# A warm-up on zeros from VectorE, a delta product over 128 rows, and the first weight product ahead of the first x A tiles

### What is the reference?

```python
delta = lora_B @ lora_A * 0.5                        # 512x512, rank 64
norm  = (weight + delta) / exp(scale_log)            # groups of 128
w_q   = codebook_level(norm) * exp(scale_log)        # 8 levels, 7 cuts
y     = x @ (w_q + delta).T
x     = x + attention(y @ Wqkv + bqkv) @ Wo + bo
w     = ffn_scale * (qweight - zero_point)           # 512x512, int32 in
base  = x @ W.T                                      # MoE base
hl    = x @ [A, Wr].T                                # expert rank and gate logits
moe   = base + 2 * gated(hl) @ B                     # top 2 of 8 experts
out   = x + moe @ w.T + ffn_bias
```

### Which lines change?

The idle work of TensorE becomes fp32 products of a block of zeros, which VectorE writes at the start, in place of transposes of the identity that GpSimd builds; 7 of them stand ahead of the delta and 4 behind it (13 and 3 before). VectorE also zeroes the lower 64 rows of the two low-rank factors, and the delta product runs over 128 rows. In the load queue `q0` and `moe0` stand ahead of `hlT` and `x0`. VectorE prepares the first quarter of `w` ahead of the scaling of the condition weight, and TensorE runs `G_first` ahead of `x_hl(0, 4)`.

```diff
-    WARM_UP = 13
-    FILL = 3
+    WARM_UP = 7
+    FILL = 4
...
+        blank = sb("blank", [P, P])
...
             load("cond_w0", cond_n[:, 0:2, :], cond_w[:, 0:2, :])
+            load_proj_weights(0)
             load("hlT", hlT[:, :, :], hl_t)
             load("x0", xT[:, 0, :, :], x_t[0])
-            load_proj_weights(0)
             load_proj_weights(1)
...
+            dve.memset(blank[:, :], 0.0).then_inc(blank_ready, 1)
+            dve.memset(lora[RANK:P, :, :], 0.0).then_inc(lora_rows_ready, 1)
             dve.wait_ge(loaded["small"], 16)
...
             w_delta_first()
+            w_full(0)
             dve.wait_ge(wd_ready, 1)
             dve.wait_ge(inv_scale_ready, 1)
             dve.tensor_tensor(blocks(0), blocks(0), inv_scale[:, 0:GROUPS // 2].unsqueeze(2).to_broadcast(
                 [P, GROUPS // 2, P]), ALU.mult).then_inc(norm_first_ready, 1)
-            w_full(0)
             pick(0, 0)
...
-            pe.wait_ge(ident_ready, 1)
+            pe.wait_ge(blank_ready, 1)
             def idle_turns(n):
                 for _ in range(n):
-                    pe.transpose(psum[6][:, 0:P], ident[:, :], ident[:, :])
+                    pe.matmul(psum[6][:, 0:P], blank[:, :], blank[:, :], start=True, stop=True)
...
             pe.wait_ge(loaded["lora_a"], 16)
+            pe.wait_ge(lora_rows_ready, 1)
             for o in range(CT):
-                pe.matmul(psum[o][:, :], lora[0:RANK, 0, o * P:(o + 1) * P], lora[0:RANK, 1, :], start=True, stop=True)\
+                pe.matmul(psum[o][:, :], lora[:, 0, o * P:(o + 1) * P], lora[:, 1, :], start=True, stop=True)\
                   .then_inc(delta_done, 1)
...
+            G_first()
             pe.wait_ge(loaded["hlT"], 16)
             x_hl(0, 4)
-            G_first()
             G_product(1)
...
+            pe.wait_ge(ident_ready, 1)
+
             def v_rows(h, bank):
```

More of the change, by code:

```diff
@@ L226, in block_kernel @@
         ghT_hi_ready = sem("ghT_hi_ready")
+        blank_ready = sem("blank_ready")
         dve_step = sem("dve_step")
@@ L260, in block_kernel @@
         ones_ready = sem("ones_ready")
+        lora_rows_ready = sem("lora_rows_ready")
         y_bias_ready = sem("y_bias_ready")
```

### What did one profiled run look like?

One profiled execution on the slowest core, in us unless ns is written; L12 is line 12 of the kernel. 1 busy time (PEld: TensorE's weight loads), 2 busy tenths in 40 slices (PEclk: granted clock), 3 DMA queues, 4 the chain that ended last, 5 costly groups with the idle time before them and its releaser, 6 DMA issues.

```text
span 105.9 us, 1445 instructions
## 1 busy us (share of the span) xinstructions
PE 100.9 (95%) x507; PEld 83.1 (79%) x507; DVE 67.8 (64%) x162; ACT 52.1 (49%) x92; POOL 31.8 (30%) x40
## 2 busy tenths in 40 slices
PE   4999999999999999999999999999999999999980
PEld 4746658889788899899888787888898888888750
DVE  0279799979999999625999753004946802572441
ACT  4067898999989942844222139272037204002000
POOL 4000146799809580299000047400000400000000
PEclk9999999999999999999999999999999999999999
DMA  1899999970000000000000000000000640000083
GB/s 43 171 365 303 413 398 406 408 288 0 0 3 0 0 0 0 3 6 0 0 0 0 0 0 0 0 0 6 0 0 0 228 168 0 6 0 0 3 297 99
DMA packets 4471, 9.57 MB, mean 90 GB/s; under 512 B 752, under 2 KB 1008, under 8 KB 4464
## 3 DMA queue, kind: packets, MB, share of 16 engines
q1 hardware_dynamic: 4384, 9.35, 24.8%
q10 hardware_dynamic: 80, 0.13, 0.3%
HBM read 7.38 MB, written 2.10 MB: 90 GB/s over the span
## 4 chain that ended last, share of the span: by engine, by line
PE 85%; DMA 6%; DVE 2%; SPq 2%; ACT 1%; issue 1%; DVEq 1%
PE psum L858 19%; PE psum L856 19%; PE psum L857 19%; PE psum L881 7%; DMA xT<-in_x_t 6%; PE psum L891 3%; PE psum L906 3%; PE psum L897 3%; PE psum L901 3%; PE psum L1004 2%; SPq L279 2%; PE psum L1025 2%; PE psum L1019 2%; ACT moe L459 1%; PE psum L1011 1%; PE psum L922 1%
## 5 line engine op out<-in xcount | busy, mean ns | idle before, releaser
L658 DVE COPY_PREDICATED cond_work<-cond_work,psum 128x1024 f32<-128x1024 int32 x10 | 13.7, 1369 | 1.1 <-ACT cond_work L360 0.7
L856 PE MATMUL psum<-G_hi,xT_hi 128*128 128x512 f32 x32 | 12.7, 398 | 0.0
L858 PE MATMUL psum<-G_hi,xT_lo 128*128 128x512 f32 x32 | 12.5, 390 | 0.0
L857 PE MATMUL psum<-G_lo,xT_hi 128*128 128x512 f32 x32 | 12.5, 390 | 0.0
L360 ACT ACTIVATE cond_work<-cond_n,cut_bias 128x1024 f32<-128x1024 f32 x10 | 11.3, 1144 | 0.6 <-DVE cond_n L695 0.6
L575 POOL TENSOR_TENSOR hl<-hl,hl_bias 128x272 f32<-128x272 f32 (+2 forms) x4 | 3.1, 774 | 26.3 <-ACT hl L371 14.5
L520 POOL TENSOR_TENSOR xT_lo<-xT,xT_hi 128x1024 fp32r<-128x1024 f32 x4 | 9.6, 2406 | 3.2 <-DVE cond_work L664 3.2
L856 PE MATMUL psum<-xT_hi,split_b_hi 128*128 128x512 f32 x24 | 9.6, 402 | 0.0
L858 PE MATMUL psum<-xT_hi,split_b_lo 128*128 128x512 f32 x24 | 9.4, 392 | 0.0
L857 PE MATMUL psum<-xT_lo,split_b_hi 128*128 128x512 f32 x24 | 9.4, 390 | 0.0
L881 PE MATMUL psum<-hlT,xT 128*128 128x136 f32 x64 | 8.4, 281 | 0.2 <-DMA xT<-in_x_t 0.2
(11 more groups left out here) (165 smaller groups left out, 235.0 us busy)
## 6 DMA issues: line engine op xcount, KB each, us to landing
out<-cond_work SPq DMA_DIRECT2D x7, 256.0 KB, 2.1
cond_n<-in_cond_w SPq DMA_DIRECT2D x2, 512.0 KB, 6.3
xT<-in_x_t SPq DMA_DIRECT2D x2, 512.0 KB, 7.4
q_i<-in_q_t SPq DMA_DIRECT2D x4, 256.0 KB, 7.0
moe<-in_moe_w SPq DMA_DIRECT2D x4, 256.0 KB, 7.2
xT<-in_x_t SPq DMA_DIRECT2D x1, 1024.0 KB, 12.3
wqkv_n<-in_wqkv SPq DMA_DIRECT2D x1, 768.0 KB, 10.2
hlT<-in_hl_t SPq DMA_DIRECT2D x1, 272.0 KB, 5.5
```

What stands on the lines that cost most here:

```text
L658: dve.copy_predicated(half(level, h), beyond[n % len(beyond)].bitcast(I32), psum[EARLY][:, j + 1:j + 2].to_broadcast([P, 2 * C])).then_inc ...
L856: pe.matmul(out_ap, l_hi, r_hi, start=first, stop=False)
L857: pe.matmul(out_ap, l_hi, r_lo, start=False, stop=False)
L858: return pe.matmul(out_ap, l_lo, r_hi, start=False, stop=last)
```

### How long did it take before?

| | before |
|---|---|
| three timed executions | 113.09, 107.88, 113.08 us |
| the profiled execution, its own time | 107.96 us |
| its span in the trace | 105.9 us |
| TensorE busy | 100.9 us (95%) |
| VectorE, ScalarE, GpSimd busy | 67.8, 52.1, 31.8 us |
| granted TensorE clock over the span | 1.00 in every stretch |
| bytes read | 7.38 MB |

### What was expected?

TensorE was taken to set the end, 85% of the chain being its own work. Starting 0.2 us later there, with VectorE's 0.55 us in slack, gave 108.1 against 107.96 us profiled; predicted 108.2 us, range 107.4 to 110.8.

### Faster or slower?

| | before | after |
|---|---|---|
| timed executions of each kernel | 17 | 17 |
| median | 111.68 us | 109.04 us |
| shortest, longest | 107.72, 113.09 us | 108.11, 111.37 us |
| the profiled execution, its own time | 107.96 us | 109.05 us |
| its span | 105.9 us | 106.9 us |

Ten of the 17 executions of the kernel before took 111.6 us or more and one of the 17 of the changed kernel took 111.37 us; the ratio leaves these out, and so the median falls although the ratio says 0.8% slower. The 0.0083 are about 0.9 us of 108, and the two traces differ by as much: 1.09 us in own time, 1.0 us in span.

What follows compares the result with a forecast made beforehand.

Steps and rivals of the forecast that it cites:

- the start of the weight product: TensorE's G_first, ahead of the x tiles: begins near 9.5 us, after VectorE writes the first quarter of w from 8.89 us.
- The term of 0.2 us: Sum on TensorE after G_first (3.60 us) and x tiles (2.09 us) swap: 0.2 us later.
- The delta "takes 4.12 us": Low-rank delta product on TensorE: still starts when its factors land, at 4.49 us, and takes 4.12 us.
- the predicted cost of 0 to 2 us: Delta on TensorE: its 128 rows raise the clock within the delta at latest, costing 0 to 2 us.
- The shift of VectorE "on an engine with slack": VectorE's scaling and the picks behind it shift 0.55 us, on an engine with slack.
- The executions of 113 us: Two executions out of three, untraced, at 113 us: what the change can move; most should come out at 108 to 110.
- The predicted mechanism: TensorE staying at 1.2 GHz through the delta would cost another 4.12 us, most of the missing 5.2.
- Its estimate that work over 64 rows does not raise the clock: Old delta over 64 rows on TensorE: does not raise the clock when the warm-up just failed to.
- 0.5 on faster: Whole kernel: chance 0.5 of being faster by over 2%, set against the median of 113.08 us.

### Why was the prediction wrong?

**The main cause.** The changed kernel is 0.8% slower (1.0083, interval [1.0052, 1.0114]) mainly because the first weight product of TensorE (`G_first`) now stands ahead of the x A tiles and waits for loads that land later than theirs. The x tiles needed their load, which landed at 9.16 us, and started at 9.30. The weight product needs q0 (landed at 9.57), VectorE's `w_full(0)` (to 10.15) and moe0 (landed at 10.2), and started at 10.30 us. The last of these is moe0, here by a narrow margin. With q0 and moe0 issued by ScalarE the product started at 9.78 us, and without the four idle products behind the delta (the fill) at 10.38 us, each time 0.1 us behind the landing of moe0 (9.7 and 10.3), while VectorE was done at 9.42 and 9.5. The products behind it, for the other three quarters of `G` (`G_product`), began 1.01 us later in the changed kernel (15.83 instead of 14.82 us), and what followed stayed about 1.0 us late.

With load order, `w_full(0)` and the weight product put back, and the new warm-up kept, the ratio was 1.0025, interval [0.9983, 1.0067]: about 0.6 of the 0.9 us are the order's, 0.59 us in the traces. That interval still overlaps the one of the whole change by a little; with the fill left out as well, over 12 executions, it was 1.0029, [1.0001, 1.0057]. The new order alone, with the old warm-up, gave 1.0048, [0.9978, 1.0118], over three executions, which decides nothing. The two parts do not simply add. In the changed kernel TensorE stood idle for 0.42 us ahead of the weight product, so there its wait alone sets the 1.0 us. With the order put back the delta and the fill kept TensorE busy until 9.9 us, which is the other 0.42 us. In time the new warm-up's part is 0.0025, and 0.0029 with the fill left out, near the edge of what the runs resolve; what makes it up is not shown, since without the fill the traced chain was that of the kernel before.

**The step that failed: the start of the weight product.** The prediction let VectorE write the first quarter of w at 8.89 us and the product begin near 9.5, and so summed to 0.2 us. It gave q0 and moe0 no landing times. Moved ahead of 784 KB (hlT and x0) and issued 1.18 us earlier, both landed only 0.5 us earlier: q0 at 9.57 us, so that VectorE could not start at 8.89, and moe0 at 10.2. The term of 0.2 us measured 1.0. That the median of 109.04 us lies between the predicted 107.4 and 110.8 us does not bear the sum out.

**The delta "takes 4.12 us".** It took 4.75 us in the changed kernel, where TensorE then stood idle for 0.42 us, so this cost nothing there. The first weight loads of the delta came 0.86 us apart, those behind them 0.43. With the new warm-up the delta took 3.96 to 4.83 us in five other traces: the predicted cost of 0 to 2 us for the clock to rise within the delta was 0 to 0.9 us beside the shortest.

**The shift of VectorE "on an engine with slack".** The scaling moved not 0.55 but 1.16 us (8.89 to 10.05). In the changed kernel the slack just held: `split_b_hi`, the end of VectorE's and ScalarE's chain, was ready at 14.93 us, and the products that read it started at 15.58. With the weight product run on zeros, so that it waited for no load and started at 9.14 us, that chain became the next limit (TensorE waited until 14.77 us for `split_b_hi`) and the ratio fell only to 1.0055, [1.0025, 1.0086]. With q0 and moe0 issued by ScalarE and `w_full(0)` still further ahead it was 1.0147, [1.0120, 1.0173].

**The executions of 113 us.** The predicted mechanism, a spell at the lower level of the clock through the delta, is borne out by one trace. It is of an execution of 111.68 us of the kernel with the new order and the old warm-up; none of 113 us was traced. It shows the delta at 7.19 us instead of 4.12, the fill at 0.91 instead of 0.55 and the weight product at 4.47 instead of 3.60: 4.3 us, where that execution stood 4.02 us above the same kernel's shortest (111.68 against 107.66). The prediction put 4.12 us on the delta alone; it was 3.07. Its estimate that work over 64 rows does not raise the clock is not shown as a rule: in that trace the weight loads stayed 0.86 us apart through the delta over 64 rows, but in the profiled execution of the kernel before those of the same delta came 0.43 us apart from 5.44 us on.

With the new warm-up and the fill kept, or x tiles behind the delta, such times nearly vanished: one above 111 us in 17, and none in the 4, 4, 12 and 12 timed executions of the other kernels. That one, of 111.37 us, has a mean granted clock of 0.984 on record, where twelve long executions of the kernel before, timed beside these kernels, read 0.999 or 1.00; so it may be of another kind. But all this moves the median, not the ratio, and the prediction put 0.5 on faster by weighing the median of three, 113.08 us, as if it were the kernel's own time: of 17 executions, seven took 107.72 to 108.72 us. Whether the products on zeros, the delta over 128 rows or the earlier start of the warm-up (1.05 instead of 1.53 us) did it was not tried.

The Trainium skill, "TensorE: Matmul & The Clock Gate", in "What's actually happening", calls 1.2 GHz the default and says that activity releases the engine to 2.4 GHz; the trace of 111.68 us agrees, by weight loads 0.86 and then 0.43 us apart. The Trainium skill warns on the same page, in "Seeing it yourself", not to trust each recorded clock event; the trace agrees here too: the column of the granted clock reads 1.00 throughout that execution.

### What carries over to other kernels?

Before an operation is moved ahead of another, list everything that it waits for, with the time at which each landed, and add the engine work between landing and use: here two loads, the last of which landed at 10.2 us, and 0.55 us of VectorE stood against one load that had landed at 9.16. Where an operation waits for several things, compare the end of each: the chain of waits named VectorE, and moe0 came last. When a helper step is pulled forward on another engine, what it pushes back is the next limit, even where the chain of waits doesn't name it yet. Price what a change does to the path and what it does to the number of long executions as two terms.

### What was not expected of the hardware?

- A load issued earlier did not land earlier by as much. q0 issued at 3.60, 2.42 and 1.35 us (the last on ScalarE's queue) landed at 10.1, 9.57 and 8.85 us: 2.25 us earlier issue, 1.2 us earlier landing. The landing also varies: issued at 2.42 us it took 7.15, 6.84 and 6.4 us in three traces.
- In the trace of the execution of 111.68 us the granted clock reads 1.00 while weight loads of fp32 products come 0.86 us apart, and also when they come 0.43 us apart. The spacing was the better witness.
- With q0 and moe0 issued by ScalarE, leaving four idle products out where TensorE had nothing else to do (a hole of 1.76 us in the one traced execution, of 109.53 us) went with three of four executions at 111.2 to 111.4 us, where the same kernel with them had 109.3 to 109.7 us in all four. The three have a mean granted clock of 0.984 on record, the traced one 1.00.
